# A kernel for cross interactions: seven weight loads wait for gathers, GpSimd's work is reordered, two low parts move to GpSimd, and the end is summed on VectorE

## The chip, the cores and the metric

One Trainium2 chip, all 8 cores, the same program on each with an eighth of the 1024 rows. The metric is the device time in microseconds of the slowest core.

## What is computed

39 table lookups per row give x0 of shape (rows, 39, 16). Two cross layers follow, each with 128 maps and a relu, their sums over the last axis, and a small network of three matrices on top:

```python
def cross_layer(x0, xk, W, b):
    out = einsum('bhd,bmd,shm->bsd', xk, x0, W) + b[None, :, None]
    return relu(out)
x1 = cross_layer(x0, x0, W1, b1)
x2 = cross_layer(x0, x1, W2, b2)
h = concatenate([x1.sum(-1), x2.sum(-1), dense_ctx], axis=1)
h = relu(h @ W_top1 + b_top1)
h = relu(h @ W_top2 + b_top2)
y = h @ W_top3
```

All is float32. Where the kernel uses the type fp32r for speed, it splits an operand into a rounded high part and the rest, the low part, and adds three products.

## The kernel before

**Tiles and groups.** A core has 128 rows of 16 columns, in 16 tiles of 128 (row, column) pairs. The tiles form six groups: groups 0 and 1 have two tiles each (0 and 1, 2 and 3), groups 2 to 5 three (4 to 6, 7 to 9, 10 to 12, 13 to 15). A group needs 6 (the first two) or 8 gathers, of 44 in all, in order.

**A group's way.** GpSimd gathers table rows by indirect DMA (`gather`, L358). SyncE waits for all gathers of the group, writes them to memory in `circle` (L330), reads them back shifted as `pairs` (L340) and `near` (L341). `form_pairs` (L267) multiplies the two, in three pieces per group: VectorE for groups 0 and 1, GpSimd for groups 2 to 5. Group 0 goes another way, without memory: TensorE spreads its rows by selection matrices (`spread_x0`, L415), ScalarE copies `near` (L577). TensorE turns x0 (`turn_x0`, L397, waits for the DMA of `near`) and does layer 1 in seven chunks (`layer1`, L428, chunk 0 waits for the first piece of pairs). ScalarE's `first_maps` (L553) adds the bias, takes the relu and rounds; VectorE's `maps_to_low` (L655) forms the low part.

**Layer 2** (`layer2`, L441) takes ten weight pieces q per tile, four of the 39 fields each (the last three), three matmuls per piece, into five PSUM banks in turn. Pieces 2, 5 and 8 are scaled by x0 on VectorE (`macs`, L606), the seven others on ScalarE (`scale`, L535), into the seven blocks of a `scaled` buffer. GpSimd adds neighbouring blocks (`add_block`, L365: add n of tile t waits for ScalarE's block n and for VectorE's scales that land up to there, and the next tile's fold waits for all adds), VectorE reduces the rest in four quarters (`fold`, L619).

**Weights.** SyncE loads the pieces (`w2_load`, L307): 0 and 1 early, then 2 to 9 once group 0 is gathered (L321 to L323). ScalarE rounds them (`w2_to_high`, L567): 2 to 6 ahead of `first_maps(0)`, 7 behind it. VectorE forms all low parts (`w2_to_low`, L255).

**Orders written out by hand.** GpSimd's is the list `POOL_WORK` (L82), where "hold" waits for layer 2's first piece. Where layer 1 lies between the pieces of layer 2 is set by plans (L288 to L295): a plan maps a tile, counted from the group's first, to places. SPREAD starts two tiles ahead (x0 after piece 0, chunk 0 after piece 1), DENSE puts all of it in the tile ahead (x0 after piece 0, chunks 0 and 1 after piece 1). Group 1 has NEXT, group 2 DENSE, groups 3 to 5 SPREAD. VectorE's is `ORDER` (L693). Every engine works through its list in order.

**The end.** In the last tile VectorE adds two blocks (`pair_last`, L634), TensorE sums three blocks by an identity matrix (`sum_last`, L497) into a bank, VectorE reduces it (`fold_last`, L642), ScalarE takes the relu and TensorE the top network (L489 on).

Of the kernel before, what the change touches and what calls it, by code (L numbers as in the profile page):

```python
# [23 lines left out]
ALU = mybir.AluOpType  # L24
# [28 lines left out]
def build(nc, a, y_out_dram):  # L53
# [42 lines left out]
    pool_pairs = [tuple(n) for what, *n in POOL_WORK if what == "pairs"]  # L96

# [14 lines left out]
    with ExitStack() as ctx:  # L112
# [70 lines left out]
        gathered = [sem(f"gathered{g}") for g in range(NGR)]  # L183
        circle_out = [sem(f"circle_out{g}") for g in range(NGR)]
# [14 lines left out]
        w2_split = sem("w2_split")  # L199
# [23 lines left out]
        last_summed = sem("last_summed")  # L223
        last_paired = sem("last_paired")
# [7 lines left out]
        SMALL = 16 * 3  # L232
        TOP = 16 * 8
# [6 lines left out]
        last_bank = y_bank[:, 0, :]  # L240
        LAST_BLOCKS = [3, 6, 4]
# [13 lines left out]
        def w2_to_low(engine, q):  # L255
            cols = w2_cols(q)
            engine.wait_ge(w2_rounded, q + 1)
            return engine.tensor_tensor(w2_low[:, cols], w2_raw(q), w2_high[:, cols].bitcast(F32), ALU.subtract)

# [35 lines left out]
        PLANS = {1: NEXT, 2: DENSE}  # L295
# [10 lines left out]
        def _(sp):  # L306
# [13 lines left out]
            sp.dma_start(bias[:, :], a["b2"]).then_inc(bias_in, 16)  # L320
            sp.wait_ge(gathered[0], 16 * gathers[0])  # L321
            for q in range(2, NQ):
                w2_load(q)  # L323
            for g in range(1, NGR):
                n = gathers[g] * D
                sp.wait_ge(gathered[g], 16 * gathers[g])
# [30 lines left out]
        def _(pool):  # L357
            def gather(begin, end):  # L358
                for n in range(begin, end):
# [3 lines left out]
                                            ).then_inc(gathered[g], 16)  # L363
# [32 lines left out]
        def _(pe):  # L396
# [44 lines left out]
            def layer2(t, q):  # L441
# [4 lines left out]
                if t == 0:  # L446
                    pe.wait_ge(w2_split, q + 1)
# [31 lines left out]
            for t in range(NT):  # L479
                for q in range(NQ):  # L480
# [6 lines left out]
                    if q == SUM_AFTER and t >= 2:  # L487
                        sum_rows(t - 2)
# [8 lines left out]
            def sum_last(n):  # L497

                if n == 3:
                    pe.wait_ge(pool_added, pool_steps(NT))  # L500
                    pe.wait_ge(dve_read, NV * (NT - 1) + 2)
                if n == 4:
                    pe.wait_ge(last_paired, 1)
                if n == 6:
                    pe.wait_ge(act_scaled, NA * NT)
                mm = pe.matmul(last_bank, blocks_ident[:, :], scaled[:, (NT - 1) % BUFFERS, n, :],  # L506
                               start=(n == LAST_BLOCKS[0]), stop=(n == LAST_BLOCKS[-1]))
                if n == LAST_BLOCKS[-1]:
                    mm.then_inc(last_summed, 1)
# [287 lines left out]
```

## Time and profile before

| | us |
|---|---|
| three runs, median (lowest to highest) | 200.15 (199.77 to 202.34) |
| the profiled execution | 200.26 |
| its span on the slowest core, core 1 | 198.4 |
| its spans, cores 0 to 7 | 183.8, 198.4, 189.3, 197.7, 183.9, 182.2, 184.8, 182.4 |
| busy on core 1: TensorE, weight loads, VectorE, ScalarE, GpSimd | 170.5, 128.7, 129.9, 137.3, 132.9 |

The profile is of one execution; the span goes from a core's first to its last instruction, and the profiled execution's time is 1.9 us longer. In the rows, PE is TensorE, DVE VectorE, ACT ScalarE, POOL GpSimd, SP SyncE (SPq: its issues of DMAs). A row of a timeline has start, length, engine, line, operation, output and inputs, count, and in brackets the idle time before it with what ended it; "remote" stands where nothing of the core did.

### The profile page before, as it was taken

To read this page: it belongs to the slowest core of one execution; us is meant where nothing else is said; L and a number is where in the kernel's file an instruction comes from. 1 tells how busy PE (TensorE), PEld (TensorE's weight loads), DVE (VectorE), ACT (ScalarE), POOL (GpSimd) and SP (SyncE) were. 2 spreads that over 40 slices of the span, in tenths; PEclk is the share of its full clock that TensorE was granted. 3 is DMA by queue.
4 is the path that set the end of the run, shared out by engine and by line. 5 is a ranking of instruction groups with operands and counts; after the bars stand their busy time and mean duration, and the time that the engine had idled before them with its cause. 6 is when DMAs were issued, how large, how long until landed. Compare 5 with 4: busy or idle time off the path is not lost.

```text
span 198.4 us, 2588 instructions; the slowest of 8 cores (182.2 to 198.4 us)
## 1 busy us (share of the span) xinstructions
PE 170.5 (86%) x703; PEld 128.7 (65%) x703; DVE 129.9 (65%) x297; ACT 137.3 (69%) x477; POOL 132.9 (67%) x108
## 2 busy tenths in 40 slices
PE   0994579996009999999999999999999999999984
PEld 0783458774007866777776877776777768878661
DVE  0250818692082966799579977779965698898721
ACT  3114228962235956998779997799987799999520
POOL 4788007778859833988788898825998475768500
PEclk9999579999655999999999999999999999999999
DMA  4839353014925990000176000185000000000000
GB/s 98 227 96 244 102 118 70 8 8 101 175 48 104 195 238 24 0 2 6 26 140 144 5 0 5 26 175 109 0 0 0 0 0 5 2 0 0 0 0 0
DMA packets 11406, 12.41 MB, mean 63 GB/s; under 512 B 2699, under 2 KB 9851, under 8 KB 11392
## 3 DMA queue, kind: packets, MB, share of 16 engines
q1 hardware_dynamic: 9984, 11.92, 26.7%
q0 software_dynamic: 1408, 0.34, 2.1%
q8 instruction: 5, 0.08, 0.2%
q14 instruction: 9, 0.07, 0.2%
HBM read 11.67 MB, written 0.57 MB: 62 GB/s over the span
## 4 chain that ended last, share of the span: by engine, by line
PE 66%; ACT 10%; DVE 8%; another core or an unknown queue 7%; issue 4%; DMA 3%; SPq 1%; DVEq 0%; ACTq 0%
PE y_bank L460 17%; PE y_bank L462 15%; PE y_bank L461 15%; PE x_bank L436 12%; ACT scaled L549 7%; DMA w_parts<-in_w 3%; DVE scaled L614 2%; PE p_bank L468 2%; DVE x_sum L631 1%; PE y_bank L506 1%; DVE pairs L281 1%; ACT x_high L558 1%; ACT x_bank L555 1%; PE y_bank L528 1%
## 5 line engine op out<-in xcount | busy, mean ns | idle before, releaser
L549 ACT ACTIVATE scaled<-y_bank,x 128x128 f32<-128x128 f32 x432 | 122.7, 607 | 29.0 <-PE y_bank L462 22.7
L614 DVE SCALAR_TENSOR_TENSOR scaled<-y_bank,x,scaled 128x128 f32<-128x128 f32 x192 | 72.1, 446 | 37.5 <-PE y_bank L462 17.1
L460 PE MATMUL y_bank<-w_high,x_low 128*128 128x512 f32 (+1 forms) x160 | 73.7, 460 | 13.1 <-DVE x_low L657 13.1
L372 POOL TENSOR_TENSOR scaled<-scaled 128x512 f32<-128x512 f32 x46 | 59.5, 1295 | 24.2 <-DVE scaled L614 20.7
L462 PE MATMUL y_bank<-w_high,x_high 128*128 128x512 f32 (+1 forms) x160 | 63.2, 395 | 0.0
L461 PE MATMUL y_bank<-w_low,x_high 128*128 128x512 f32 (+1 forms) x160 | 63.2, 395 | 0.0
L361 POOL DMA_INDIRECT emb<-in_table,idx x44 | 47.1, 1070 | 22.1 <-PE y_bank L462 10.8
L460 PEld LDWEIGHTS y_bank<-w_high,x_low 128*128 128x128 f32 x160 | 30.7, 192 | 24.2 <-DVE x_low L657 14.0
L631 DVE TENSOR_REDUCE x_sum<-scaled 128x32 f32<-128x640 f32 (+4 forms) x60 | 40.5, 698 | 0.0
L461 PEld LDWEIGHTS y_bank<-w_low,x_high 128*128 128x128 f32 x160 | 30.9, 193 | 8.4
L462 PEld LDWEIGHTS y_bank<-w_high,x_high 128*128 128x128 f32 x160 | 30.7, 192 | 6.9
L436 PE MATMUL x_bank<-pairs,w_parts 117*128 117x384 f32 (+3 forms) x84 | 32.3, 491 | 2.9 <-DVE pairs L281 2.6
L281 POOL TENSOR_TENSOR pairs<-pairs,near 117x1152 f32<-117x1152 f32 (+1 forms) x12 | 25.2, 2126 | 4.8 <-DMA near<-circle 4.8
L436 PEld LDWEIGHTS x_bank<-pairs,w_parts 117*128 117x128 f32 (+1 forms) x84 | 17.6, 213 | 7.9 <-issue 4.2
L412 PE MATMUL y_bank<-sel 117*117 117x468 f32 x33 | 9.8, 463 | 5.3 <-ACT sel L573 5.3
L412 PEld LDWEIGHTS y_bank<-sel 117*117 117x117 f32 x33 | 7.5, 234 | 6.8 <-ACT sel L573 5.3
L565 ACT ACTIVATE x<-x_sum 128x128 f32<-128x128 f32 x16 | 7.0, 440 | 4.0 <-DVE x_sum L646 2.2
L570 ACT ACTIVATE w_high<-scaled 128x512 fp32r<-128x512 f32 (+1 forms) x10 | 6.1, 627 | 4.6 <-DMA scaled<-in_w 4.3
L555 ACT ACTIVATE x_bank<-x_bank,b_col 128x384 f32<-128x384 f32 (+1 forms) x6 | 3.4, 559 | 6.9 <-PE x_bank L436 6.9
L468 PEld LDWEIGHTS p_bank<-row_sum,x 128*128 128x128 f32 x32 | 5.2, 188 | 4.1 <-ACT x L565 3.3
L657 DVE TENSOR_TENSOR x_low<-x_bank,x_high 128x384 fp32r<-128x384 f32 (+1 forms) x6 | 3.0, 506 | 5.5 <-ACT x_high L558 5.5
L468 PE MATMUL p_bank<-row_sum,x 128*128 128x8 f32 x32 | 5.5, 244 | 1.2 <-ACT x L565 1.2
(56 smaller groups left out, 57.3 us busy)
## 6 DMA issues: line engine op xcount, KB each, us to landing
pairs<-circle SPq DMA_DIRECT2D x8, 409.5 KB
scaled<-in_w SPq DMA_DIRECT2D x9, 256.0 KB
pairs<-circle SPq DMA_DIRECT2D x4, 351.0 KB
wt<-in_W_top SPq DMA_DIRECT2D x2, 512.0 KB
w_parts<-in_w SPq DMA_DIRECT2D x1, 819.0 KB
emb<-in_table,idx POOLq DMA_INDIRECT x44
near<-circle SPq DMA_DIRECT2D x12, 58.5 KB
pairs<-circle SPq DMA_DIRECT2D x2, 273.0 KB
```

Of the source, the lines that this page charges most:

```text
L281: return engine.tensor_tensor(out, far, base, ALU.mult)
L361: pool.indirect_dma_start(emb[:, n * D:(n + 1) * D], None, a["table"], bass.IndirectOffsetOnAxis(ap=idx[:, n:n + 1].bitcast(U32), axis=0)) ...
L372: pool.tensor_tensor(here, here, there, ALU.add).then_inc(pool_added, 1)
L412: pe.matmul(y_bank[0:JM, RING - 1, 0:4 * JM], sel[:, 0, :], sel[:, 0:4, :].rearrange("p c n -> p (c n)"), start=True, stop=True)
L436: mm = pe.matmul(x1_bank[:, 0:used[g]], w1_sum[0:rows, c, :], pairs[0:rows, g % 2, c, 0:used[g]], start=(c == 0), stop=(c == CH - 1))
L460: pe.matmul(dst, low, w2_high[:, cols], start=True, stop=False)
L461: pe.matmul(dst, high, w2_low[:, cols], start=False, stop=False)
L462: mm = pe.matmul(dst, high, w2_high[:, cols], start=False, stop=True)
L468: pe.matmul(p2_bank[:, t * per_tile:(t + 1) * per_tile], x2[:, t % 2, :], row_sum[:, :], start=True, stop=True).then_inc(p2_summed, 1)
L549: ins = act.activation(field(t, n, k), y_bank[:, q % RING, k * S:(k + 1) * S], ACT.Copy, scale=x0[:, g % 2, u * M + m:u * M + m + 1])
L614: ins = dve.scalar_tensor_tensor(out=block, in0=y_bank[:, q % RING, k * S:(k + 1) * S], scalar=x0[:, g % 2, u * M + m:u * M + m + 1], in1= ...
L631: dve.tensor_reduce(x2_sum[:, t % 2, cols], slots(t)[:, cols, pool_adds(t):, :], AX_XY, ALU.add).then_inc(reduced, 1)
```

## The change

- SyncE issues weight load 2 early; loads 3 to 9 wait for group 0's gathers and for the first three of group 1's six.
- ScalarE rounds pieces 2 to 5 ahead of `first_maps(0)`, 6 and 7 behind it.
- GpSimd forms the low parts of pieces 5 and 7, ahead of its hold; waits for low parts go by engine.
- GpSimd's order: see the list. Group 3's layer 1 gets plan DENSE. Tile 5 has two adds where it had three.
- The last tile: the pairing and the matmuls of `sum_last` go; VectorE reduces the four blocks left at once; ScalarE's relu of tile 13 comes at the end of its scales; TensorE opens the second top layer's bank with the bias ahead of the sums.

```diff
-    POOL_WORK = [("gather", 12), ("bias",), ("hold",), ("gather", 16), ("add", 1, 1), ("add", 1, 2),
-                 ("pairs", 2, 0), ("pairs", 2, 1), ("pairs", 2, 2),
-                 ("gather", 4), ("add", 2, 1), ("add", 2, 2), ("add", 3, 1), ("add", 3, 2),
-                 ("pairs", 3, 0), ("pairs", 3, 1), ("pairs", 3, 2),
-                 ("add", 4, 1), ("add", 4, 2), ("gather", 4),
-                 ("add", 5, 1), ("add", 5, 2), ("add", 5, 3), ("gather", 4),
-                 ("add", 6, 1), ("add", 6, 2), ("add", 6, 3),
-                 ("pairs", 4, 0), ("pairs", 4, 1), ("pairs", 4, 2),
-                 ("add", 7, 1), ("add", 7, 2), ("gather", 4),
+    POOL_WORK = [("gather", 12), ("bias",), ("split", 5), ("split", 7), ("hold",), ("gather", 12), ("add", 1, 1), ("add", 1, 2),
+                 ("add", 2, 1), ("add", 2, 2), ("pairs", 2, 0), ("pairs", 2, 1), ("gather", 2), ("pairs", 2, 2), ("gather", 2),
+                 ("add", 3, 1), ("add", 3, 2), ("add", 4, 1), ("add", 4, 2), ("gather", 4),
+                 ("add", 5, 1), ("add", 5, 2), ("pairs", 3, 0), ("pairs", 3, 1), ("pairs", 3, 2), ("gather", 4),
+                 ("add", 6, 1), ("add", 6, 2), ("add", 6, 3), ("gather", 4),
+                 ("add", 7, 1), ("add", 7, 2), ("pairs", 4, 0), ("pairs", 4, 1), ("pairs", 4, 2), ("gather", 4),
                  ("add", 8, 1), ("add", 8, 2), ("add", 8, 3),
...
-        PLANS = {1: NEXT, 2: DENSE}
+        PLANS = {1: NEXT, 2: DENSE, 3: DENSE}
...
+            w2_load(2)
             sp.wait_ge(gathered[0], 16 * gathers[0])
-            for q in range(2, NQ):
+            sp.wait_ge(half_gathered, 16 * HALF)
+            for q in range(3, NQ):
                 w2_load(q)
...
+                if what == "split":
+                    w2_to_low(pool, n[0]).then_inc(w2_split_pool, 1)
...
-                    if q == SUM_AFTER and t >= 2:
+                    if q == SUM_AFTER and 2 <= t < NT - 1:
                         sum_rows(t - 2)
...
-            for c in range(3):
+            for c in range(H1 // P):
                 if c == 2:
                     pe.wait_ge(act_scaled, NA * NT - 2)
+                if c == 3:
+                    pe.wait_ge(act_scaled, NA * NT - 1)
                 top_x1(c)
-            for n in LAST_BLOCKS:
-                sum_last(n)
-            top_x1(3)
-            sum_rows(NT - 2)
-            sum_rows(NT - 1)
+            pe.wait_ge(dve_read, NV * NT)
+            pe.matmul(h2_bank, bt2_ones[:, H2:H2 + ROWS], bt2_ones[:, 0:H2], start=True, stop=False)
+            for t in range(NT - 3, NT):
+                sum_rows(t)
...
             for k in range(H1 // P):
-                if k == H1 // P - 1:
-                    pe.matmul(h2_bank, bt2_ones[:, H2:H2 + ROWS], bt2_ones[:, 0:H2], start=False, stop=False)
...
-            for q in range(2, 7):
+            for q in range(2, 6):
                 w2_to_high(q)
             act.wait_ge(small_in, SMALL)
             first_maps(0)
-            w2_to_high(7)
+            for q in range(6, 8):
+                w2_to_high(q)
...
-                    if t >= 2 and n == RELU_AFTER:
+                    if t >= 2 and n == (RELU_AFTER if t < NT - 1 else NA - 1):
                         relu_x2(t - 2)
...
-            def pair_last():
...
             def fold_last():
-                dve.wait_ge(last_summed, 1)
+                t = NT - 1
+                dve.wait_ge(act_scaled, NA * NT)
+                dve.wait_ge(dve_read, NV * NT)
+                dve.wait_ge(pool_added, pool_steps(NT))
                 dve.wait_ge(folded, NT - 2)
-                dve.tensor_reduce(x2_sum[:, (NT - 1) % 2, :], last_bank.rearrange("p (s k) -> p s k", k=MB),
-                                  AX_X, ALU.add).then_inc(reduced, 1)
+                dve.tensor_reduce(x2_sum[:, t % 2, :], slots(t)[:, :, pool_adds(t):, :],
+                                  AX_XY, ALU.add).then_inc(reduced, 1)
...
-            for q in range(5, 8):
-                w2_to_low(dve, q).then_inc(w2_split, 1)
+            for q in [q for q in dve_splits if 5 <= q < 8]:
+                w2_to_low(dve, q).then_inc(w2_split_dve, 1)
```

## Rows read from the trace of the kernel before

**Rows 1.** The list of cores: span and mean granted TensorE clock.

```profile
core 1: 198.4 us, clock 0.948
...
core 5: 182.2 us, clock 0.995
core 6: 184.8 us, clock 0.990
```

**Rows 2.** Timeline of TensorE, core 1: first matmul of tiles 0, 2, 4.

```profile
29.39 0.50 PE L460 MATMUL y_bank<-w_high,x_low 128*128 128x512 f32 x1 [1.48 <-DVE x_low L657]
...
59.14 0.79 PE L460 MATMUL y_bank<-w_high,x_low 128*128 128x512 f32 x1 [11.27 <-DVE x_low L657]
...
81.40 0.50 PE L460 MATMUL y_bank<-w_high,x_low 128*128 128x512 f32 x1 [0.32 <-DVE x_low L657]
```

**Rows 3.** The same on core 5: first matmul of tiles 0 and 4.

```profile
22.12 0.50 PE L460 MATMUL y_bank<-w_high,x_low 128*128 128x512 f32 x1 [1.48 <-DVE x_low L657]
...
65.14 0.50 PE L460 MATMUL y_bank<-w_high,x_low 128*128 128x512 f32 x1 [2.46 <-DVE x_low L657]
```

**Rows 4.** Timelines of ScalarE and VectorE, core 1.

```profile
17.64 0.38 ACT L577 ACTIVATE near<-y_bank 117x256 f32<-117x256 f32 x1 [6.77 <-remote]
...
55.30 1.47 DVE L614 SCALAR_TENSOR_TENSOR scaled<-y_bank,x,scaled 128x128 f32<-128x128 f32 x4 [9.52 <-remote]
```

**Rows 5.** Windows, core 5: engines' busy us (count), granted clock, DMA share, GB/s.

```profile
14.00:21.00 7.00, 6.44 (x35) 5.16 (x35) 5.20 (x9) 3.69 (x7) 6.19 (x5) 1.00 0.97 272
```

**Rows 6.** Timeline of ScalarE, core 5: rounding of weights, first maps.

```profile
18.37 1.29 ACT L570 ACTIVATE w_high<-scaled 128x512 fp32r<-128x512 f32 x2 [1.60 <-DMA scaled<-in_w]
...
20.74 0.45 ACT L555 ACTIVATE x_bank<-x_bank,b_col 128x256 f32<-128x256 f32 x1
```

**Rows 7.** Timelines of GpSimd (gathers 6 and 9) and SyncE (weights), core 5.

```profile
9.62 1.00 POOL L361 DMA_INDIRECT emb<-in_table,idx  x1 [0.27 <-issue]
...
13.41 1.00 POOL L361 DMA_INDIRECT emb<-in_table,idx  x1 [0.27 <-issue]
...
12.43 3.68 SPq L308 DMA_DIRECT2D scaled<-in_w  x8
```

**Rows 8.** Windows, core 0, columns as in rows 5.

```profile
23.00:27.00 4.00, 4.00 (x12) 3.13 (x11) 2.17 (x5) 3.17 (x10) 2.75 (x3) 0.57 0.23 39
```

**Rows 9.** Timelines of GpSimd and SyncE, core 1: tile 4, then group 4.

```profile
88.34 1.29 POOL L372 TENSOR_TENSOR scaled<-scaled 128x512 f32<-128x512 f32 x1 [0.76 <-DVE scaled L614]
...
93.64 0.99 POOL L361 DMA_INDIRECT emb<-in_table,idx  x1 [0.27 <-issue]
...
96.19 1.28 SPq L330 DMA_DIRECT2D circle<-emb  x3
```

**Rows 10.** Timelines of SyncE and GpSimd, core 5: group 4.

```profile
81.70 1.27 SPq L330 DMA_DIRECT2D circle<-emb  x3
...
94.99 6.34 POOL L281 TENSOR_TENSOR pairs<-pairs,near 117x1152 f32<-117x1152 f32 x3 [1.21 <-DMA near<-circle]
```

**Rows 11.** Timeline of TensorE, core 5: ends of tiles 4, 6, 7; group 4's chunk 0.

```profile
72.06 0.28 PE L468 MATMUL p_bank<-row_sum,x 128*128 128x8 f32 x2
...
91.91 0.39 PE L468 MATMUL p_bank<-row_sum,x 128*128 128x8 f32 x2 [0.35 <-ACT x L565]
...
99.11 0.39 PE L468 MATMUL p_bank<-row_sum,x 128*128 128x8 f32 x2
...
101.34 0.81 PE L436 MATMUL x_bank<-pairs,w_parts 117*128 117x384 f32 x2
```

**Rows 12.** VectorE and TensorE at the end of core 1; a reduction's group, core 5.

```profile
186.72 1.06 DVE L631 TENSOR_REDUCE x_sum<-scaled 128x32 f32<-128x256 f32 x3
189.55 0.69 DVE L646 TENSOR_REDUCE x_sum<-y_bank 128x128 f32<-128x512 f32 x1 [1.77 <-PE y_bank L506]
...
193.83 0.69 PE L526 MATMUL y_bank<-bt_ones 1*128 1x256 f32 x2
...
L631 DVE TENSOR_REDUCE x_sum<-scaled 128x32 f32<-128x896 f32 x4 | 4.3, 1094 | 0.0
```

More of the change, by code:

```diff
@@ L96, in build @@
     pool_pairs = [tuple(n) for what, *n in POOL_WORK if what == "pairs"]
+    pool_splits = [n[0] for what, *n in POOL_WORK if what == "split"]
+    dve_splits = [q for q in range(NQ) if q not in pool_splits]
     def pool_adds(t):
@@ L183, in build @@
         gathered = [sem(f"gathered{g}") for g in range(NGR)]
+        half_gathered = sem("half_gathered")
         circle_out = [sem(f"circle_out{g}") for g in range(NGR)]
@@ L198, in build @@
         w2_rounded = sem("w2_rounded")
-        w2_split = sem("w2_split")
+        w2_split_dve = sem("w2_split_dve")
+        w2_split_pool = sem("w2_split_pool")
         paired_dve = sem("paired_dve")
@@ L232, in build @@
         SMALL = 16 * 3
+        HALF = gathers[1] // 2
         TOP = 16 * 8
@@ L258, in w2_to_low, with wait_split @@
             return engine.tensor_tensor(w2_low[:, cols], w2_raw(q), w2_high[:, cols].bitcast(F32), ALU.subtract)
+        def wait_split(engine, q):
+            if q in pool_splits:
+                engine.wait_ge(w2_split_pool, pool_splits.index(q) + 1)
+            else:
+                engine.wait_ge(w2_split_dve, dve_splits.index(q) + 1)
         def wait_paired(engine, g, n):
@@ L325, in _ @@
                 n = gathers[g] * D
-                sp.wait_ge(gathered[g], 16 * gathers[g])
+                sp.wait_ge(gathered[g], 16 * (gathers[g] - (HALF if g == 1 else 0)))
                 for j in range(J):
@@ L524, in _ @@
             for k in range(H1 // P):
-                if k == H1 // P - 1:
-                    pe.matmul(h2_bank, bt2_ones[:, H2:H2 + ROWS], bt2_ones[:, 0:H2], start=False, stop=False)
                 pe.wait_ge(h1_by_dve if k % 2 else h1_by_act, k // 2 + 1)
-                mm = pe.matmul(h2_bank, h1[:, k, :], wt2[:, k, :], start=(k == 0), stop=(k == H1 // P - 1))
+                mm = pe.matmul(h2_bank, h1[:, k, :], wt2[:, k, :], start=False, stop=(k == H1 // P - 1))
             mm.then_inc(top_sum, 1)
@@ L543, in scale @@
                 if t == 1 and n < NA - 1:
-                    act.wait_ge(w2_split, n + 1)
+                    wait_split(act, n)
                 if t == 2 and n < NQ - NA + 1:
-                    act.wait_ge(w2_split, NA + n)
+                    wait_split(act, NA - 1 + n)
                 act.wait_ge(y_for_act, NA * t + n + 1)
@@ L632, in fold, with fold_last @@
                                   AX_XY, ALU.add).then_inc(reduced, 1)
-            def pair_last():
+            def fold_last():
                 t = NT - 1
-                here, there = scaled[:, t % BUFFERS, 4, :], scaled[:, t % BUFFERS, 5, :]
-                dve.wait_ge(act_scaled, NA * t + 6)
+                dve.wait_ge(act_scaled, NA * NT)
                 dve.wait_ge(dve_read, NV * NT)
-                dve.tensor_tensor(here, here, there, ALU.add).then_inc(last_paired, 1)
-            def fold_last():
-                dve.wait_ge(last_summed, 1)
+                dve.wait_ge(pool_added, pool_steps(NT))
                 dve.wait_ge(folded, NT - 2)
-                dve.tensor_reduce(x2_sum[:, (NT - 1) % 2, :], last_bank.rearrange("p (s k) -> p s k", k=MB),
-                                  AX_X, ALU.add).then_inc(reduced, 1)
+                dve.tensor_reduce(x2_sum[:, t % 2, :], slots(t)[:, :, pool_adds(t):, :],
+                                  AX_XY, ALU.add).then_inc(reduced, 1)
             def copy_x0(g):
@@ L680, in _ @@
                               ALU.subtract).then_inc(apart_split, 1)
-            for q in range(2):
-                w2_to_low(dve, q).then_inc(w2_split, 1)
+            for q in [q for q in dve_splits if 0 <= q < 2]:
+                w2_to_low(dve, q).then_inc(w2_split_dve, 1)
             for n in range(NP):
@@ L685, in _ @@
             copy_x0(0)
-            for q in range(2, 5):
-                w2_to_low(dve, q).then_inc(w2_split, 1)
+            for q in [q for q in dve_splits if 2 <= q < 5]:
+                w2_to_low(dve, q).then_inc(w2_split_dve, 1)
             maps_to_low(0)
-            for q in range(5, 8):
-                w2_to_low(dve, q).then_inc(w2_split, 1)
+            for q in [q for q in dve_splits if 5 <= q < 8]:
+                w2_to_low(dve, q).then_inc(w2_split_dve, 1)
             ORDER = [("mac", 0), ("behind", 0), ("fold", 2, 3), ("mac", 1), ("fold", 1, 0), ("behind", 1), ("mac", 2),
@@ L700, in _ @@
                         macs(t, *n)
-                    if what == "behind" and t == NT - 1 and n[0] == 2:
-                        pair_last()
                     if what == "behind" and t == 0 and n[0] == 0:
-                        for q in range(8, NQ):
-                            w2_to_low(dve, q).then_inc(w2_split, 1)
+                        for q in [q for q in dve_splits if 8 <= q < NQ]:
+                            w2_to_low(dve, q).then_inc(w2_split_dve, 1)
                         sum_p1(0)
```

20 lines of the change are left out of this document (2 added, 18 removed).

## The prediction

> **What bounds the kernel now.** I read the list of cores first. Core 1 sets the time with 198.4 us while core 5 needs 182.2 [rows 1], the same program on the same amount of work, so 16 us of the metric are not the work itself. Then TensorE's idle gaps, in order of time, on both cores. Layer 2 begins at 29.39 on core 1 and at 22.12 on core 5; group 2 (tile 4) begins at 81.40 and at 65.14 [rows 2, 3]. From there to the end both take the same 117.0 us (198.4 - 81.4 and 182.2 - 65.1), at TensorE's own pace: a tile's 30 matmuls take 7.2 us, 0.24 each, with nothing between [rows 11]. So there are two regimes: behind tile 4 TensorE is the bound, and before tile 4 the slow core loses 7.3 us ahead of layer 2 and 9.0 more up to tile 4 (52.0 against 43.0).
>
> What are these losses? On core 1 ScalarE's copy of `near` begins at 17.64, late, and no row of the core releases it ("remote"), and the same holds for VectorE's first pairs; again VectorE's scale at 55.30 waits 9.52 us with its operands long there [rows 4]. Cores 1 and 3 show both, core 2 smaller ones, cores 4 to 7 none at the same places in the program. The first lies in the weight stream (DMA share 0.97, 272 GB/s from 14 to 21 us on core 5, alike on core 1 [rows 5]), the second beside the stream of group 2's pairs. I read them as instructions that come late through a full DMA system; the profile doesn't prove it.
>
> **Weights 3 to 9 behind half of group 1's gathers.** The eight weight loads begin at 12.43 on core 5, 1.8 us behind the sixth gather (9.62 + 1.00). Now seven of them wait for the ninth, 13.41 + 1.00 [rows 7], so they begin at 16.2, 3.8 later. Position for position, load 3 takes the place of load 2. ScalarE rounds pieces 2 to 5 ahead of `first_maps(0)` now; piece 5 stands third in the stream, where the piece begun at 18.37 stands [rows 6]. 18.37 + 3.8 + 0.6 for the rounding = 22.8, against 20.74 where the maps begin now [rows 6]: layer 2 starts 2.0 us later. Bounds: 0, if the loads land faster alone, and 3.8. I take 2.0.
>
> In that time TensorE is idle 1.5 + 2.0 = 3.5 us. Core 0, soon behind its own gap at this place, had a mean granted clock of 0.57 from 23 to 27 us with TensorE busy throughout [rows 8], mostly the lower level of 1.2 GHz: 1.7 us lost. Core 5, with a gap of 1.48 [rows 3], kept 1.00. I take 1.5 us (bounds 0 and 3.4, twice core 0's; core 1 too ran low behind 59.14, where its first matmul takes 0.79 us against 0.50 [rows 2]).
>
> What is bought with it: the first late start. ScalarE's `near` and VectorE's pairs come at 15 to 16 us, and now the queues are nearly empty there. I take all 7.3 us away on core 1 (bounds 0 and 7.3). The Trainium skill, "DMA: Bandwidth & Descriptors", section "Queues, rings and completion order", says that each DMA engine takes its queues in turn, a packet at a time. By that rule a small transfer wouldn't wait for the end of a long stream and holding weights back would win nothing; the rows only show that the late starts lie in streams, so this is a rival below.
>
> **Low parts 5 and 7 on GpSimd.** Two passes of 0.6 us leave VectorE, which isn't the bound there. GpSimd's pass costs about one add of the same 128x512, 1.3 us. Piece 7 is rounded at about 24.9 (22.8, then 0.8 for the maps and two roundings of 0.6), so GpSimd is free at 26.2 rather than at 24.8, when its hold ends (layer 2 from 24.1, a field 0.7); TensorE asks for pieces 5 and 7 at 27.6 and 29.0. Cost on TensorE 0 (bounds 0 and 2.6, two passes uncovered). Queued behind is the gather of group 2: 0.9 us later against TensorE, hidden on core 1 by the second late start, and 0.9 on the others.
>
> **GpSimd's new order, groups 2 and 3.** 12 gathers instead of 16 are harmless for group 2 (it needs 8 of them). Group 3's pairs move from tile 4 to behind `add(5, 2)`, with its layer 1 all in tile 6 (DENSE). When does that add end? On core 1 in tile 4, with GpSimd waiting for VectorE's scale, `add(4, 2)` began at 88.34 and took 1.29: 8.2 us behind the tile's start at 81.40 [rows 2, 9]. A tile without layer 1 takes 7.2 (91.91 to 99.11 [rows 11]). So the first pairs, 2.7 us, are there 8.2 + 2.7 = 10.9 us after tile 5's start, and TensorE asks for them 7.2 + 1.9 = 9.1 after it (1.9 from the start of tile 8, at 99.4, to 101.34 [rows 11]). TensorE waits 1.8 us. Maps at the end of a dense tile cost 0.3 (81.40 [rows 2]; 2.5 on core 5 [rows 3]). Bounds for the two: 0.3 and 4.3.
>
> **Group 4: the new chain.** Its last four gathers now stand behind group 3's pairs; they stood in tile 4 or 5. From tile 5's start: add 8.2; pairs 6.3 [rows 10]; four gathers 5.0 and landing 1.6 (GpSimd ends 89.63 and 94.63, SyncE's `circle` begins at 96.19 [rows 9]); then from `circle` to the pairs' operands 13.3 (81.70 to 94.99, where GpSimd had waited 1.21 for this very transfer [rows 10]). Sum 34.4. TensorE turns x0 of group 4 in tile 8, first field: tile 5 7.2; tile 6 with all of layer 1 12.7 (72.06 to 91.91 is 19.9 for both tiles, less 7.2 [rows 11]); the wait above 1.8; tile 7 7.2; 0.8 into tile 8. Sum 29.7. TensorE stands 4.7 us at `turn_x0(4)`. Then the first pairs come 2.7 us behind the operands and are wanted 1.1 behind them: 1.6 more. Together 6.3 us. Slack elsewhere on GpSimd can't help, since TensorE takes its instructions in order. Bounds: 0 if add and gathers ran as early as today, 8.0 if GpSimd is 1.7 us behind with its adds and gathers. The gap is three times that of core 5 at the start, so I add one episode of the lower clock: 2.0 us (bounds 0 and 3.4). Group 5 has 1 to 4 us of slack left after this, and the adds of tiles 8 to 10 come no later against TensorE than now: 0.
>
> **The end.** VectorE's pairing pass and TensorE's six matmuls of `sum_last` go, one reduction of 4 blocks (2048 elements per partition) comes. 896 take 1.09 us [rows 12], so about 2.4. It begins where the three quarter folds end, with the pass of 1.26 ahead of them gone: 186.72 + 1.06 - 1.2 = 186.6, and ends at 189.0; the present one ends at 189.55 + 0.69 = 190.2 [rows 12]. Gain 1.2, and 0.6 for the bias matmul that leaves the chain between layers (0.69 [rows 12], overlapping a little). Together -1.8 (bounds -2.5 and 0, the latter if the fold waits for ScalarE's moved relu).
>
> **The sum,** on core 1: -7.3 + 2.0 + 1.5 + 1.8 + 0.3 + 6.3 + 2.0 - 1.8 = +4.8. The profiled execution took 200.26 us, 0.1 over the median of 200.15, so 205.0 by the median.
>
> **Rivals.** First, both late starts vanish. For it: VectorE's stream of instructions is shorter by two passes and their waits, so its stalled instruction moves, and four cores have none. Against it: all four cores of die 0 stall at the same instruction in the second tile, and nothing in the change moves group 2's stream away from it (both shift by 2 to 3 us). Then the slowest core is one like core 6, 184.8 [rows 1]: + 1.9 around the span (200.26 - 198.4), + 12.1 (the sum without -7.3), + 0.9 = 199.7 us.
>
> Second, faster: GpSimd's new order costs TensorE nothing. It is the one mechanism of group 4: if its `circle` goes out 13.3 us before TensorE comes to x0 (by 14.6 us behind tile 5's start, where I have it at 21.1), the terms 1.8, 6.3 and 2.0 fall away: 194.9. For it: GpSimd waits for nobody in much of the middle today and its order has slack of two tiles. Against it: the adds wait for VectorE [rows 9] whatever the order is.
>
> Third, the weights' shift doesn't cure the first late start. The delay of 2.0 and the half clock of 1.5 then hide behind it, 7.3 comes back: 208.8. For it: the late starts are on one die only, so their cause may be outside the core's own queues, and the skill's rule above would have it so.
>
> **Chances.** Forecast 0.40, both gone 0.22, order free 0.23, first late start stays 0.15. The range reaches from the second rival to a little above the third: 194.5 to 210. About 2% (4.0 us) is what a measurement of this kernel can tell from no change: 196.1 to 204.2. Faster is nearly all of the second rival, 0.22. Within 2%: the first rival and the part of the forecast in which a wait is up to 1 us shorter, 0.33. Slower: the rest, 0.45.
>
> **What would show it.** `near` and the first pairs at 15 to 16.5 us on all cores; `first_maps(0)` at 22 to 23; TensorE gaps of about 2 us before layer 1 of group 3 and of 4 to 6 us before `turn_x0(4)`, released by the DMA of `near`, then about 1.6 by GpSimd's pairs, with a granted clock of 0.50 behind them; the last reduction about 2.4 us long; on cores 1 and 3 still a "remote" wait of some 9 us in tile 1. The prediction is wrong if `circle` of group 4 is issued before tile 7 begins, if no core has the second late start, or if both are there.

## The result and the profile after

The changed kernel takes 213.68 us (median of four runs, 211.41 to 215.32), the one before 199.96 in the runs beside it (199.28 to 202.34). Without the one execution of each that lay over 1.5% above the fastest of its kernel (215.32 and 202.34), it is 1.066 times as long, 95% interval 1.055 to 1.078. Slower, as forecast, but by 13.7 us and not by 4.8, and above the range.

Some numbers below need one thing more: in some executions of most of these kernels two or four cores ran at a mean granted clock of 0.79 to 0.85 over their whole span, as die 1 did in all four runs of the changed kernel.

The list of cores of the profiled execution (213.97 us) comes first, cut to three.

```profile
core 1: 208.3 us, clock 0.908
...
core 3: 212.2 us, clock 0.911
...
core 5: 205.7 us, clock 0.822
```

Core 5, at a clock of 0.82, is now nearly as slow as die 0 ([rows 1]: 182.2). Core 3 sets the time. TensorE's timeline there, at the places of [rows 2], and at its waits for group 3's pairs and in `turn_x0(4)`:

```profile
29.96 0.50 PE L470 MATMUL y_bank<-w_high,x_low 128*128 128x512 f32 x1 [1.48 <-DVE x_low L648]
...
60.50 0.50 PE L470 MATMUL y_bank<-w_high,x_low 128*128 128x512 f32 x1 [1.42 <-DVE x_low L648]
...
83.34 0.49 PE L470 MATMUL y_bank<-w_high,x_low 128*128 128x512 f32 x1 [0.32 <-DVE x_low L648]
...
102.08 1.14 PE L446 MATMUL x_bank<-pairs,w_parts 117*128 117x384 f32 x2 [2.46 <-POOL pairs L287]
...
126.48 0.54 PE L416 MATMUL x_bank<-ident,near 39*128 39x39 f32 x3 [4.13 <-DMA near<-circle]
...
129.28 0.98 PE L446 MATMUL x_bank<-pairs,w_parts 117*128 117x384 f32 x1 [0.69 <-POOL pairs L287]
```

Tile 0 starts at 29.96, where the slow core started before ([rows 2]: 29.39). Each stretch behind it got longer: to tile 2 30.5 us (29.7), to tile 4 22.8 (22.3), and from there to the end 128.9 (117.0 by the prediction's own count). The late instructions of [rows 4] on core 3, ScalarE and VectorE:

```profile
20.98 0.38 ACT L572 ACTIVATE near<-y_bank 117x256 f32<-117x256 f32 x1 [9.00 <-remote]
...
44.74 1.47 DVE L610 SCALAR_TENSOR_TENSOR scaled<-y_bank,x,scaled 128x128 f32<-128x128 f32 x4 [5.82 <-remote]
```

The first is as late as ever with the weights held back. The brackets count all idle time, not lateness: on the other seven cores of this trace `near` begins at 15.0 to 16.0, so here it is some 5 us late. The second bracket fell from 9.52 us to 5.82, but ScalarE, which feeds VectorE's next scale, stood longer still:

```profile
50.01 4.37 ACT L544 ACTIVATE scaled<-y_bank,x 128x128 f32<-128x128 f32 x16 [7.68 <-PE y_bank L472]
```

The profile names TensorE, but the product that this block reads was done at 40.16, and ScalarE's own block before it at 42.33. The chain of group 4, GpSimd and SyncE on core 3:

```profile
98.05 1.29 POOL L380 TENSOR_TENSOR scaled<-scaled 128x512 f32<-128x512 f32 x1 [0.17 <-POOL scaled L380]
99.30 6.17 POOL L287 TENSOR_TENSOR pairs<-pairs,near 117x1152 f32<-117x1152 f32 x3
...
109.49 1.00 POOL L369 DMA_INDIRECT emb<-in_table,idx  x1 [0.27 <-issue]
...
126.50 6.17 POOL L287 TENSOR_TENSOR pairs<-pairs,near 117x1152 f32<-117x1152 f32 x3 [3.92 <-DMA near<-circle]
```

```profile
112.63 1.27 SPq L338 DMA_DIRECT2D circle<-emb  x3
```

From the pairs' start to `near`'s landing (126.5) 27.2 us; the prediction had 6.3 + 5.0 + 1.6 + 13.3 = 26.2 for the same steps. TensorE's low clock stands behind each gap, as windows of core 3 show (columns as in [rows 5]):

```profile
20.00:28.00 8.00, 6.49 (x18) 5.29 (x19) 4.10 (x7) 2.57 (x5) 2.84 (x1) 0.57 0.58 165
...
102.00:106.00 4.00, 3.92 (x8) 2.52 (x9) 0.11 (x1) 0.00 (x0) 3.81 (x3) 0.57 0.00 0
126.00:134.00 8.00, 6.84 (x17) 4.52 (x18) 1.72 (x5) 1.79 (x6) 7.21 (x4) 0.57 0.00 0
204.00:209.00 5.00, 4.90 (x16) 3.96 (x16) 0.77 (x3) 0.74 (x2) 0.00 (x0) 0.56 0.00 0
```

Group 3's wait and the end each have one too, and neither was priced. At the end no gap stands ahead of it: TensorE had only short matmuls from 197.7 on, and the clock was at 0.50 from 202 to 208. The reduction is as long as forecast (2.4), then the second top layer runs slowly:

```profile
200.09 2.29 DVE L637 TENSOR_REDUCE x_sum<-scaled 128x128 f32<-128x2048 f32 x1
...
205.66 3.24 PE L523 MATMUL y_bank<-wt,h 128*128 128x256 f32 x8
```

### The profile page after: what moved, and what is told of

It reads as the page before. It is cut to its first block, busy times and chain, and to the rows that moved or that the text cites. A ratio compares the mean times of both kernels' runs of the same rounds, so it can differ in the third digit from the quotient of the medians.

```text
span 212.2 us, 2573 instructions; the slowest of 8 cores (202.0 to 212.2 us)
## 1 busy us (share of the span) xinstructions
PE 178.1 (84%) x697; PEld 134.1 (63%) x697; DVE 129.8 (61%) x294; ACT 136.1 (64%) x477; POOL 134.3 (63%) x109
## 4 chain that ended last, share of the span: by engine, by line
PE 50%; POOL 11%; ACT 10%; DMA 10%; issue 6%; DVE 5%; another core or an unknown queue 4%; SPq 2%; POOLq 0%; ACTq 0%; DVEq 0%
PE y_bank L470 11%; PE x_bank L446 11%; PE y_bank L472 10%; PE y_bank L471 10%; ACT scaled L544 7%; POOL pairs L287 5%; DMA near<-circle 3%; DMA scaled<-in_w 3%; POOL emb L369 3%; DVE scaled L610 3%; POOL scaled L380 2%; PE p_bank L478 2%; DMA circle<-emb 2%; DMA emb<-in_table,idx 1%
## 5 line engine op out<-in xcount | busy, mean ns | idle before, releaser
L544 ACT ACTIVATE scaled<-y_bank,x 128x128 f32<-128x128 f32 x432 | 121.3, 598 | 42.6 <-PE y_bank L472 34.9
L380 POOL TENSOR_TENSOR scaled<-scaled 128x512 f32<-128x512 f32 x45 | 58.2, 1295 | 37.6 <-DVE scaled L610 32.9
L470 PE MATMUL y_bank<-w_high,x_low 128*128 128x512 f32 (+1 forms) x160 | 75.3, 471 | 4.1 <-DVE x_low L648 3.5
L369 POOL DMA_INDIRECT emb<-in_table,idx x44 | 45.8, 1041 | 11.3 <-issue 11.0
L446 PE MATMUL x_bank<-pairs,w_parts 117*128 117x384 f32 (+3 forms) x84 | 37.2, 556 | 11.1 <-POOL pairs L287 4.5
L446 PEld LDWEIGHTS x_bank<-pairs,w_parts 117*128 117x128 f32 (+1 forms) x84 | 19.9, 244 | 18.1 <-issue 10.6
L287 POOL TENSOR_TENSOR pairs<-pairs,near 117x1152 f32<-117x1152 f32 (+1 forms) x12 | 24.9, 2102 | 6.4 <-DMA near<-circle 6.4
L416 PE MATMUL x_bank<-ident,near 39*128 39x39 f32 x16 | 2.4, 259 | 8.9 <-ACT near L572 4.7
L257 POOL TENSOR_TENSOR w_low<-scaled,w_high 128x512 fp32r<-128x512 f32 x2 | 4.1, 2069 | 7.7 <-ACT w_high L565 7.7
L416 PEld LDWEIGHTS x_bank<-ident,near 39*128 39x128 f32 x16 | 1.7, 159 | 10.9 <-issue 6.4
```

The costliest lines, as they stand in the source:

```text
L287: return engine.tensor_tensor(out, far, base, ALU.mult)
L369: pool.indirect_dma_start(emb[:, n * D:(n + 1) * D], None, a["table"], bass.IndirectOffsetOnAxis(ap=idx[:, n:n + 1].bitcast(U32), axis=0)) ...
L380: pool.tensor_tensor(here, here, there, ALU.add).then_inc(pool_added, 1)
L446: mm = pe.matmul(x1_bank[:, 0:used[g]], w1_sum[0:rows, c, :], pairs[0:rows, g % 2, c, 0:used[g]], start=(c == 0), stop=(c == CH - 1))
L470: pe.matmul(dst, low, w2_high[:, cols], start=True, stop=False)
L544: ins = act.activation(field(t, n, k), y_bank[:, q % RING, k * S:(k + 1) * S], ACT.Copy, scale=x0[:, g % 2, u * M + m:u * M + m + 1])
```

## Experiments

Eighteen kernels in five lots; each lot ran on one chip, beside the kernel before (its median in brackets). Times are medians and ranges in us.

**Each part alone** (200.04).

```diff
# only_hold: weight 2 early, 3 to 9 behind half of group 1's gathers; ScalarE's order
+            w2_load(2)
             sp.wait_ge(gathered[0], 16 * gathers[0])
+            sp.wait_ge(half_gathered, 16 * HALF)
# only_order: POOL_WORK of after without its splits
+        PLANS = {1: NEXT, 2: DENSE, 3: DENSE}
# only_split: ("split", 5), ("split", 7) behind ("bias",) and their semaphores
# only_end: after's end of TensorE, VectorE and ScalarE
```

> The kernel before with the weights' change alone (load 2 early, 3 to 9 behind half of group 1's gathers, pieces 6 and 7 rounded behind the first maps). Theory (late instructions come through full queues, but on die 0 only, and the weights' shift doesn't cure them): ScalarE's copy of near or VectorE's first pairs is still late on a core of die 0, layer 2 begins 0 to 1 us later there and 2 us later on die 1, with one more stretch of the lower clock: +1 to +4 us. Rival (the shift cures the first late start): -3 to -5 us. Second rival: the late instruction of tile 1 moves, since another stream lies over it: then the VectorE wait in tile 1 is at another place than in the kernel before.

200.6 (200.41 to 201.05). The theory's mechanism holds, at a smaller price than its +1 to +4 us, and neither rival shows. Tile 0 starts at 29.11 on core 1 ([rows 2]: 29.39), and on die 1 at 23.6 to 25.7, 1 to 3 us later than before. On core 1 `near` is late although the DMA share was 0.08 from 12 to 16 us, where it was due (0.68 in the kernel before); the weights came from 16 us on:

```profile
20.93 0.38 ACT L581 ACTIVATE near<-y_bank 117x256 f32<-117x256 f32 x1 [8.68 <-remote]
```

> The kernel before with GpSimd's new order and the dense plan for group 3 alone. Theory: TensorE waits 2 to 2.5 us for group 3's first pairs in tile 6, and 4 to 5 us for the DMA of near in tile 8, then 0.7 to 1.6 for pairs, each with a stretch of the lower clock behind it: +9 to +13 us. Rival (most of the loss lies in the early tiles): +3 us or less.

209.52 (206.95 to 211.01): the order alone costs 9.5, as the theory had it. TensorE on core 5 stands in `turn_x0(4)`:

```profile
110.47 0.54 PE L403 MATMUL x_bank<-ident,near 39*128 39x39 f32 x3 [6.32 <-DMA near<-circle]
```

> The kernel before with the new end alone. Theory: the chain gets shorter by 1.8 us, but TensorE's last stretch falls to the lower clock while VectorE reduces, which gives about 1.9 back: -0.5 to +0.5 us. Rival (the clock fell in the changed kernel for reasons of its earlier gaps): -1.8 us.

199.62 (198.44 to 200.84): next to nothing won, as the theory had it. On core 1 the reduction takes 2.29 us, then TensorE's eight last matmuls 2.73 (before 2.2), in a window with a granted clock of 0.71 where the kernel before had 1.00.

> The kernel before with the low parts of pieces 5 and 7 on GpSimd alone. Theory: 0 to +1 us, the passes are covered and group 2's gathers come 1 to 2 us later. Rival (moving two instructions off VectorE shifts its late instruction): a change of more than 3 us either way, with the VectorE wait of tile 1 at another place.

202.14 (200.0 to 207.31): 2.1 slower by the median, between theory and rival, with ranges that overlap. The late scale of tile 1 is the second now and no longer the third (VectorE, core 1); as in every trace it is the first of its group of four, right behind the program's waits:

```profile
53.13 1.49 DVE L627 SCALAR_TENSOR_TENSOR scaled<-y_bank,x,scaled 128x128 f32<-128x128 f32 x4 [9.64 <-remote]
```

**Each part taken out of the changed kernel, and 24 small instructions ahead of VectorE's work** (199.58).

```diff
# before_vec24
+            for n in range(24):
+                dve.memset(pad[:, n:n + 1], 0.0)
             dve.wait_ge(w1_in, 16)
```

> The changed kernel with GpSimd's order and plans of before (the two low parts still on GpSimd). Theory: no TensorE gap ahead of groups 3 and 4, 9 to 13 us less than the changed kernel: 201 to 205. Rival (the order's loss is small beside the early tiles): above 208.

205.68 (201.74 to 206.83), 8.0 under the changed kernel and just above the theory.

> The changed kernel with the weight loads and ScalarE's order of before. Theory (the hold costs 0 to 2 us, as alone): 211 to 214. Rival (the hold lets other costs in, or shifts the late instruction to a worse place): under 210.

211.2 (209.49 to 214.25), 2.5 under it, at the theory's lower edge.

> The changed kernel with all low parts on VectorE. Theory: 211.5 to 213.5, as the two passes alone cost 2 us in the kernel before. Rival (they are covered here): 213 to 215.

210.24 (209.27 to 215.99), 3.4 under it and under theory and rival. Singles add up to 0.6 + 9.5 - 0.4 + 2.1 = 11.8 of the 13.7 us, and the order is by far the largest both ways. The two small removals are not clear of each other or of the changed kernel (211.41 to 215.32, in another lot).

> The kernel before with 24 tiny memsets of a spare tile at the head of VectorE's list, where it waits for weights until 8.7 us anyway. Theory (the late instruction is the first behind a boundary in VectorE's stream of instructions, wherever that falls): the unexplained VectorE wait of tile 1 on die 0 moves 20 to 24 instructions ahead (or another one comes), and the time changes by more than 1 us with it, either way. Rival (it is tied to the group 2 stream or to the work itself): it stays at the third scale of tile 1, and the time within 0.5 us.

199.25 (198.04 to 200.63), as the rival had it. The late scale stays the same instruction of the program, the third of tile 1, at 54.40 on core 5 [8.06]. The Trainium skill, "Runtime: NRT & Kernel Launch", section "Instruction fetch mechanics", says that each sequencer fetches its instructions in blocks of 256 through a DMA queue of its own, mostly hidden. A fixed block boundary would have moved by 24 instructions here; the trace doesn't agree with that reading. The page of the profile does list DMA queues of kind "instruction", but none of their few recorded packets marks a hold.

**Gathers ahead of pairs; fillers at the end and at the start; the stream held** (199.95).

```diff
# order_gather_first: only_order with group 4's last gathers moved
-  ("pairs", 3, 0), ("pairs", 3, 1), ("pairs", 3, 2), ("gather", 4),
+  ("gather", 4), ("pairs", 3, 0), ("pairs", 3, 1), ("pairs", 3, 2),
# end_filled: only_end with 5 + 2 matmuls of 512 columns around sum_rows
+                    pe.matmul(y_bank[:, 0, :], x1_high[:, 0, 0:P], w2_high[:, 0:BANK], start=True, stop=True)
# stream_held: on SyncE, ahead of group 2's pairs
+                if g == 2:
+                    sp.wait_ge(x1_split, 2)
# start_filled
-WARM_UP = (30, 3)
+WARM_UP = (30, 15)
+            warm_up(4)
```

> The kernel before with GpSimd's new order alone, but group 4's last four gathers stand ahead of group 3's pairs instead of behind them (the same instructions, moved past three pair forms of 1.3 to 3.9 us, together some 6 to 7 us). Theory (the order's 9.5 us come through the chain gathers, circle(4), pairs(4), turn_x0(4) in TensorE's stream: the wait for near there was 6.3 us on core 5, 5.2 us on core 0): circle(4) goes out some 6 us earlier, that wait falls under 1 us, and the kernel takes 201 to 204 us, against 209.5 us for the order as it stands. Rival (the order costs through the pair forms of group 3 and 4 themselves or through the late adds, not through the gathers): it stays at 207 us or more, and the idle time ahead of turn_x0(4) is gone or not without moving the time.

209.17 (207.56 to 210.5), no gain, as the rival had it. The wait for `near` went and the same time stands at group 3's pairs, core 5:

```profile
98.98 0.98 PE L433 MATMUL x_bank<-pairs,w_parts 117*128 117x384 f32 x1 [7.52 <-POOL pairs L278]
...
122.90 0.88 PE L433 MATMUL x_bank<-pairs,w_parts 117*128 117x384 f32 x2 [1.77 <-POOL pairs L278]
```

My theory named the right chain and the wrong remedy. Five us of gathers and 6.3 of pairs both stand behind tile 5's add, and whichever goes first makes the other late. The order costs since both stand there.

> The kernel before with the new end alone, and seven extra 512-column matmuls on TensorE (into a bank that nobody reads any more) while VectorE reduces the last tile and ScalarE copies p2. Theory (the new end saves some 1.8 us of work, as predicted, and gives it back since TensorE's granted clock falls to the lower level while it waits for the 2.29 us reduction, so that the eight matmuls of the second top layer take 2.7 us): the clock holds, these eight take 1.5 us or so, and the kernel comes out 0.8 to 2 us under the one before, 198 to 199.2 us where it has 200. Rival (the reduction's 2.29 us themselves eat the saving): 199.6 us as without the extra matmuls, or up to 0.5 us more.

202.53 (201.22 to 203.49): 2.6 slower, worse than theory and rival. The clock had fallen to 0.87 from 182 to 186 us, before the first filler, so the five took 2.50 us and stood ahead of `sum_rows`. Whether a held clock would have paid is untested.

> The kernel before with one wait more on SyncE: group 2's six pair and near transfers go out only after VectorE has split group 1's maps (that is, some time into tile 2's start), not at 44 to 47 us. Theory (the late VectorE or ScalarE instruction in tile 1 on the cores of one die comes while the DMA engines are 0.85 to 0.95 busy with this stream at 48 to 56 us, and is held up by it): no wait of over 2 us without a releaser on the core stands in tile 1 on any core, the slow die's spans fall by 5 to 8 us unless group 2's own maps are late instead (its layer 1 sits in tile 3, some 20 us later), and the time falls to 192 to 197 us. Rival (the late instruction has nothing to do with the stream): the same wait of 5 to 9 us stands in tile 1 on the cores of one die, and the time is 199 to 202 us.

205.21 (204.21 to 206.7). Group 2's pairs are issued at 59.00 on core 5, and the late scale stands where it stood, with a DMA share of 0.12 beside it (VectorE, then a window). The 5 us that it lost lie behind that: from tile 2 to tile 4, where layer 1 of group 2 stands, all cores take 26.1 to 27.7 us (before 21.2 to 24.9).

```profile
55.15 1.47 DVE L616 SCALAR_TENSOR_TENSOR scaled<-y_bank,x,scaled 128x128 f32<-128x128 f32 x4 [9.60 <-remote]
```

```profile
48.00:56.00 8.00, 0.00 (x0) 0.00 (x0) 0.85 (x3) 3.79 (x12) 6.33 (x6) 0.66 0.12 6
```

That ends my reading of the late starts, "instructions that come late through a full DMA system".

> The kernel before with twelve more warm-up matmuls behind turn_x0(0) and four between layer 1 of group 0 and tile 0 (15 instead of 3, and 4). Theory (behind the first late start the clock is at its lower level and costs 1 to 2 us on the cores of the late die): on these the start stays set by the late instruction, and the fillers bring it at most 1 us, on the other die tile 0 starts 2 to 3 us later without moving the slowest core: 199 to 200.5 us. Rival (the fillers stand ahead of work that is ready and push it): 201 to 203 us.

201.11 (198.19 to 203.64): at the lower edge of the rival, with a range that holds both. Core 5's second hold moved with tile 0's start, to 58.27, and so did the row's last gather, to 54.56. That was the hint: I laid every late instruction of the first 62 us, in every trace, beside GpSimd's gathers. Each one with over 2 us of idle time ahead and no releaser on its core lies within a row of twelve or more gathers, or ends at most some 3.5 us behind it.

**GpSimd's rows of gathers cut** (200.2). The kernel before has a row of twelve from the start and one of sixteen behind tile 0's first product. Both rows are cut with the same instructions, moved:

```diff
# tile1_run_split
-  ("hold",), ("gather", 16), ("add", 1, 1), ("add", 1, 2),
+  ("hold",), ("gather", 8), ("add", 1, 1), ("add", 1, 2), ("gather", 8),
# first_run_split ("apart": pool.wait_ge(paired_dve, 3))
-  ("gather", 12), ("bias",),
+  ("gather", 6), ("bias",), ("apart",), ("gather", 6),
# both_runs_split: both
```

> The kernel before with GpSimd's row of sixteen gathers cut in two: eight, then tile 1's two adds, then the other eight (the same instructions). Theory (VectorE's and ScalarE's late instructions on the cores of one die are held as long as GpSimd runs gathers in a row; the holds so far ended 1 to 3.5 us behind the row's end, 55.3 us against 52.8 us on core 1): in tile 1 the hold of 8 to 9.6 us is gone or ends near 43 us, some 3 us long at most, and what remains of it comes behind the second eight, later in tile 1 or in tile 2; the slow die's spans fall by 4 to 8 us and the time to 192 to 197 us, unless group 2's circle or group 3's are late in turn. Rival (the holds belong to the place in the program): the same waits of 8 to 9 us at tile 1's third scale, and 199 to 201 us.

193.97 (192.47 to 198.22). The theory holds: no hold over 2 us in tile 1 on any core. On core 5, where `near` still begins at 21.03 (15.1 to 15.5 on die 0), tile 2 starts at 50.48; on core 1 of before it was 59.14 [rows 2]. GpSimd, then TensorE:

```profile
41.22 1.52 POOL L372 TENSOR_TENSOR scaled<-scaled 128x512 f32<-128x512 f32 x1
44.14 1.28 POOL L372 TENSOR_TENSOR scaled<-scaled 128x512 f32<-128x512 f32 x1 [1.40 <-DVE scaled L614]
45.59 1.51 POOL L361 DMA_INDIRECT emb<-in_table,idx  x1 [0.18 <-issue]
```

```profile
50.48 0.50 PE L460 MATMUL y_bank<-w_high,x_low 128*128 128x512 f32 x1 [1.68 <-DVE x_low L657]
```

> The kernel before with the first twelve gathers cut in two: group 0's six, then the bias copy, then the last six only when VectorE has formed group 0's pairs. Theory (as above, for the first late start): the near copy and the first pairs start at 15 to 16.5 us on all eight cores instead of 19 to 21 us on one die, tile 0 at 22 to 23.5 us everywhere; group 1's circle goes out at 26 us instead of 22.7, which its plan hides; the row of sixteen gathers runs some 3 us later, so the second hold ends no earlier: 193 to 197 us. Rival (the gathers have no part in it): near and pairs stay at 19 to 21 us on one die, the circle and all behind it is some 3 us later, 200 to 203 us.

205.25 (204.08 to 207.66): my number was wrong, the mechanism shows all the more. `near` is on time on all eight cores (14.8 to 16.1), with the weight stream beside it as before (DMA share 0.94 from 16 to 21 us on core 7), and tile 0 starts at 22.0 to 24.4. But the rest of the first row now joins the second to 22 gathers, and the holds move there (core 7, ScalarE, VectorE):

```profile
15.26 0.38 ACT L579 ACTIVATE near<-y_bank 117x256 f32<-117x256 f32 x1 [3.10 <-PE y_bank L425]
```

```profile
45.10 1.47 DVE L616 SCALAR_TENSOR_TENSOR scaled<-y_bank,x,scaled 128x128 f32<-128x128 f32 x4 [13.14 <-remote]
```

The longest is on core 5, where the profile names nobody ("issue"):

```profile
50.34 1.47 DVE L616 SCALAR_TENSOR_TENSOR scaled<-y_bank,x,scaled 128x128 f32<-128x128 f32 x4 [19.18 <-issue]
```

Both scales add to a block that ScalarE had finished at 36.04 and 37.04, so 9.1 and 13.3 us of these brackets are hold; the rest is a wait for ScalarE, which was late itself.

> Both cuts at once. Theory: both holds gone, all eight cores' spans within 5 us of each other and at 184 to 190 us, time 187 to 192 us, unless a circle is now late. Rival: 200 us or more, with the waits of 5 to 9 us in their old places.

194.7 (193.16 to 195.93), above the theory, and no better than the second cut alone; spans of 187.7 to 192.5. One row of 14 remains, from 19 to 39 us, with VectorE standing up to 8.7 us beside it on die 1; core 3 of die 0 waits 7.37 for group 1's later transfer.

**Rows of eight at most, and the changed kernel with its row cut** (200.15).

```diff
# split_8_4, with "apart" as above
+  ("gather", 8), ("bias",), ("apart",), ("gather", 4), ("hold",), ("gather", 8), ("add", 1, 1), ("add", 1, 2), ("gather", 8),
# split_8_4_apart: the same, and in "hold"
-                    pool.wait_ge(y_for_act, 1)
+                    pool.wait_ge(act_scaled, 3)
# after_row_split: in the changed kernel
-  ("hold",), ("gather", 12), ("add", 1, 1), ("add", 1, 2),
+  ("hold",), ("gather", 8), ("add", 1, 1), ("add", 1, 2), ("gather", 4),
```

> The kernel before with GpSimd's gathers as eight, group 0's pairs formed by VectorE, four, then (at tile 0's first product, so next to no pause) eight, tile 1's adds, eight. Theory (a row holds VectorE and ScalarE on one die the longer, the longer it is): near and pairs in time on all cores (15 to 17 us), circle(1) at 26 to 27 us, so turn_x0(1) waits 3 to 4 us where it waited 7.4 us with six and six; the row of twelve at 18 to 33 us holds some 2 to 4 us near 33 to 35 us on one die: 190 to 194 us. Rival (group 1's later circle costs as much as the hold gave): 194 to 196 us.

192.47, with 190.56 and 191.88 beside it; two more executions, with two cores at a clock of 0.82 to 0.84, took 207.96 and 208.83. A row of twelve remains (19 to 37 us), and one die is held in it. On core 1 ScalarE's block came 3.4 us late, at 37.28, and VectorE's scale, which adds to it, behind that:

```profile
39.54 1.49 DVE L616 SCALAR_TENSOR_TENSOR scaled<-y_bank,x,scaled 128x128 f32<-128x128 f32 x4 [6.78 <-remote]
```

> As split_8_4, but the first eight gathers behind the pause wait for the third scale block of tile 0 (some 27 us) instead of its first product, so that no row is longer than eight and 3 to 4 us lie between rows. Theory: no hold over 2 us on any core; turn_x0(1) still waits 3 to 4 us; group 2's circle goes out 2 to 4 us later than in split_8_4, which its plan in tile 3 hides: 188 to 192 us. Rival (holds come with the place, or the later circles cost): a hold stays, or 193 us and more.

191.53 and 192.79, and again two with a pair at 0.81 to 0.83 (208.07 and 209.39). No instruction of tiles 0 to 2 stands much over 2 us with its operands there, the longest 2.0 (ScalarE, core 0, to 41.04); the list of cores has no slow die left:

```profile
die 0 (median of its cores): 188.3 us, clock 0.972
die 1 (median of its cores): 187.6 us, clock 0.971
```

What remains above the 182 us of an undisturbed core lies mostly between tiles 0 and 2 (26.9 us on core 1, 20.2 on core 5 of before): `turn_x0(1)` waits 3.87 us for group 1's transfer, with a granted clock of 0.50 for 4 us behind it.

> The changed kernel with its tile-1 row of twelve gathers cut into eight, tile 1's two adds, four. Theory (the row holds VectorE on one die in tile 1, 4.9 to 6.3 us on cores 0 to 3, and the first late start is left as it is): that hold goes, and the time falls by 3 to 6 us, to 207.5 to 211 us. Rival (the slow die of the changed kernel is bound by what comes behind tile 4, so that an earlier tile 2 is given back at group 3's pairs and at turn_x0(4)): 212 us or more.

207.18 (206.18 to 209.89): 6.5 under the changed kernel, a little below the theory. On core 3 tile 2 comes 23.4 us behind tile 0, in the changed kernel 30.5, so the row of tile 1 was worth 7 us there. `near` stays late on core 3, in the first row (20.82). And the hold is shorter, not gone: on cores 1 and 3 ScalarE stood 2.7 us past its operands, just behind the row of eight (31.5 to 41.6):

```profile
43.43 4.37 ACT L544 ACTIVATE scaled<-y_bank,x 128x128 f32<-128x128 f32 x16 [2.73 <-PE y_bank L472]
```

So four versions beat both kernels: `tile1_run_split` by 6.2 us with one gather entry moved, `both_runs_split` at 194.7, and the 8-4 kernels at 191 to 193, but four of the nine executions of those took 208 to 209, with two cores at the low clock. The kernel before has such pairs too (0.84 to 0.85 in three of the seven executions of the third lot); there they end at 195.5 to 196.4 us and hide behind the held die.

## Why the prediction missed

The sign was right and the size was not. By its steps:

- **"I take all 7.3 us away on core 1" failed**, and this is the step that matters. The third rival's mechanism held: the shift doesn't cure the first late start. Tile 0 starts 0.6 us later, not 3.8 earlier: 4.4 of the 9.0 us that are missing. What holds `near` is the row of twelve gathers, as first_run_split shows. The change left it whole. I had the weight stream for the cause, since both filled the same stretch; the prediction said that the profile doesn't prove it, and priced it as if it did. The rule of the Trainium skill that was quoted against it ("DMA: Bandwidth & Descriptors", "Queues, rings and completion order": queues are served in turn, a packet at a time) was the better guide. The traces agree with what it says of this case and do not show the rule itself: with the streams moved, in only_hold and in stream_held, the holds stayed.
- **The weights' cost**, 2.0 and 1.5, hid behind the late start on core 3, as the third rival has it. Core 5 shows it, at its low clock: tile 0 at 23.91, 1.8 later than [rows 3]; in only_hold, at 0.96 to 0.99, die 1 was 1 to 3 us later.
- **The wait for group 3's pairs**: 2.46 measured, 1.8 predicted; but the low clock behind it was missing from the sum. From tile 4 to tile 7 31.0 us, against 27.0 before on cores 1 and 5: +4.0 where I had +2.1.
- **Group 4's chain** came as worked out: 4.13 and 0.69 measured, 4.7 and 1.6 predicted, with the low clock behind it over the better part of 8 us where I had one episode of 2.0. Both orders of gathers and pairs (order_gather_first) show that the rest of the slack is gone too.
- **The end**, -1.8 predicted, gave nothing: on core 3 from the last matmul of layer 2 14.7 us, before 14.6 on core 1. The steps saved are there; a clock of 0.56 on the matmuls behind the reduction eats them. The bias matmul sat in the prediction's chain; the clock did not.
- **GpSimd's low parts**, predicted 0, cost 2.1 alone and 3.4 in company by the medians, with ranges that overlap. Piece 5 took 2.84 us and piece 7 1.30 on core 3. How they cost, if they do, is open.
- **The second late start** stayed, as forecast. VectorE's bracket is 5.8 and not some 9, and the new order's row is twelve long and not sixteen. But ScalarE's 7.68 stands behind it, and tile 2 still comes 30.5 us behind tile 0 (before 29.7): nothing was won by it. The 9.52 of [rows 4] was misread, too: the scale's operands were not all "long there", as ScalarE's block for it, itself 4.7 us late, ended at 48.72, which leaves 6.6 us of hold.
- **Its own signs of being wrong.** Two of the three showed. Both late starts are there on core 3. And `circle` of group 4 was issued at 112.63, before tile 7 (114.34); but this sign was badly set, as the prediction's own sum has `circle` 21.1 and tile 7 21.7 us behind tile 5's start, and the chain it was to guard came as worked out.

Of the 13.8 us between the spans (212.2 and 198.4), 0.6 + 0.8 + 0.6 come before tile 4, 4.0 by tile 7 and 7.8 behind it. Against the forecast for the same stretches (-3.8, 0, 0, +2.1, +6.5) that is 4.4, 0.8, 0.6, 1.9 and 1.3 too much.

## What to carry to other kernels

Where one die or one core is slow at the same program, lay the late instructions beside what every other engine did in those microseconds, GpSimd's issues too, over all runs and cores, before a cause is priced; the one that is busiest there needn't be it. Keep rows of GpSimd's gathers short and put its other work between them. And TensorE's new waits, 2.46 and 4.13 us long, cost twice here: price the wait, and behind it a stretch at the lower clock.

## What the runs showed of the hardware

- **Rows of gathers hold back VectorE and ScalarE, on one die only.** For the scales of tiles 0 to 2 the numbers count from when the operands and the engine's work before were done. Rows of 8 (10 to 11 us), in five kernels: nothing over 2.1 us, but for 2.3 to 2.7 on cores 1 and 3 of after_row_split. Rows of 12 to 14: up to 7.7 and 8.2 us in mid-kernel; in the first row `near` begins at up to 21.9 where undisturbed cores have it at 14.4 to 16.1. 16: up to 9.7. 22: 13.3. Every late scale, in every trace, is the first of its group, right behind waits whose signals by the records had long come; none stands inside a group. Which die it is differs from chip to chip (it was the same in both lots on one chip), and the other die has the same rows and no holds. That the rows do it is shown by cutting them, one by one and together; through what (descriptors, the way of the signals, the instruction supply, the path of a die) is open.
- **The granted clock**: 0.5 to 0.57 in stretches behind gaps of TensorE of 2.46 us and more on core 3 of the changed kernel, for 4 to 8 us, while core 5 of the kernel before kept 1.00 behind its 2.46. At the end, with short matmuls and no gap over 0.4 us ahead, 0.50, and 0.87 already ahead of the fillers. And 0.79 to 0.85 over the whole span on pairs or fours of cores: in all runs of the changed kernel, in some of eleven of the variants, and in three of the seven of the kernel before in one lot; what grants it wasn't looked into.
